# Filler products in opening and tail, checks moved beside late tiles, later rounds in layer 1 of a GNN kernel

**Profiler page.** One profiled execution on the slowest core, in us unless ns is written; L12 is line 12 of the kernel. 1 busy time (PEld: TensorE's weight loads), 2 busy tenths in 40 slices (PEclk: granted clock), 3 DMA queues, 4 the chain that ended last, 5 costly groups with the idle time before them and its releaser, 6 DMA issues.

```text
span 622.7 us, 9540 instructions
## 1 busy us (share of the span) xinstructions
PE 586.7 (94%) x3305; PEld 363.1 (58%) x3305; DVE 417.8 (67%) x1050; ACT 224.3 (36%) x582; POOL 358.2 (58%) x351
## 2 busy tenths in 40 slices
PE   5999999999999999999879999999999999999981
PEld 4766666666666668645434555568555555555540
DVE  3789988777777738768666546564357667766673
ACT  2546656565554534123213311024133233331110
POOL 4376677676767600278877776500577777765100
PEclk9999999999999999999989999999999999999995
DMA  5831233332323203432333333214344445443210
GB/s 162 262 117 17 68 97 111 85 95 77 94 83 98 84 8 119 160 94 85 93 87 96 100 100 101 68 32 180 117 118 137 136 134 152 128 134 100 76 33 22
DMA packets 28559, 63.21 MB, mean 102 GB/s; under 512 B 6671, under 2 KB 15626, under 8 KB 28506
## 3 DMA queue, kind: packets, MB, share of 16 engines
q0 software_dynamic: 15648, 40.78, 23.2%
q1 hardware_dynamic: 12570, 21.51, 10.6%
q10 hardware_dynamic: 288, 0.25, 0.2%
HBM read 49.49 MB, written 13.03 MB: 100 GB/s over the span
## 4 chain that ended last, share of the span: by engine, by line
PE 75%; issue 7%; POOL 5%; DVE 5%; DMA 4%; ACT 2%; POOLq 0%; SPq 0%
PE agg L680 41%; PE own L646 9%; PE agg L565 5%; POOL ring L500 5%; PE own L565 4%; PE turn L598 4%; PE agg L662 3%; PE mix L598 3%; PE turn L611 2%; DMA ring<-rows,rows_of 2%; PE turn L619 1%; PE mix L619 1%; ACT range_junk L868 1%; DMA features<-xt 1%; DMA counts<-pairs,counts 1%
## 5 line engine op out<-in xcount | busy, mean ns | idle before, releaser
L500 POOL DMA_INDIRECT ring<-rows,rows_of x300 | 316.4, 1055 | 192.5 <-issue 84.5
L680 PE MATMUL agg<-messages,counts 125*128 125x512 f16 x1500 | 403.0, 381 | 1.0 <-DVE messages L1000 0.9
L680 PEld LDWEIGHTS agg<-messages,counts 125*128 125x128 f16 x1500 | 141.3, 98 | 138.6 <-issue 10.6
L856 ACT ACTIVATE features<-turn,bias_t 128x125 f32<-128x125 f32 x100 | 31.1, 363 | 136.0 <-PE turn L611 136.0
L646 PE MATMUL own<-ws,features 128*125 128x256 f32 x300 | 79.5, 387 | 0.0
L1101 DVE TENSOR_TENSOR hot<-early 128x896 f16<-128x896 f16 (+1 forms) x80 | 53.6, 670 | 31.5 <-PE mix L598 30.8
L598 PE MATMUL turn<-hot 128*128 128x125 f16 x260 | 65.3, 259 | 3.6 <-DVE hot L1106 2.4
L1135 DVE TENSOR_REDUCE h<-agg 125x256 f32<-125x512 f32 x50 | 34.6, 691 | 50.0 <-PE agg L680 43.7
L646 PEld LDWEIGHTS own<-ws,features 128*125 128x125 f32 x300 | 55.5, 189 | 14.7 <-issue 3.5
L1106 DVE TENSOR_TENSOR hot<-early 128x375 f16<-128x375 f16 (+1 forms) x160 | 61.5, 427 | 0.0
L598 PE MATMUL mix<-hot 128*128 128x125 f16 x240 | 58.4, 249 | 0.0
(11 more groups left out here) (155 smaller groups left out, 539.3 us busy)
## 6 DMA issues: line engine op xcount, KB each, us to landing
ring<-rows,rows_of POOLq DMA_INDIRECT x300
rows<-messages SPq DMA_DIRECT2D x6, 768.0 KB, 4.1
out<-hot SPq DMA_DIRECT2D x25, 125.0 KB
hot<-x SPq DMA_DIRECT2D x16, 125.0 KB
features<-xt SPq DMA_DIRECT2D x5, 384.0 KB, 3.4
rows<-messages SPq DMA_DIRECT2D x3, 640.0 KB, 2.9
rows<-messages SPq DMA_DIRECT2D x3, 512.0 KB, 2.7
rows<-messages SPq DMA_DIRECT2D x3, 384.0 KB, 2.3
```

Of the source, the lines that this page charges most:

```text
L500: nc.gpsimd.indirect_dma_start(out=ring[:, n % RING, :], out_offset=None, in_=rows, in_offset=bass.IndirectOffsetOnAxis(ap=rows_of[:, ROUN ...
L680: ins = nc.tensor.matmul(agg_of(layer, pos)[:, :], counts[:, d, NP * of:NP * of + 128], messages[:, of, :], start=(q == 0), stop=(q == NT ...
L856: ins = nc.scalar.activation(halves(features_of(ORDERS[layer][pos]))[:, k, 0:NP], turn[0][:, k * NP:(k + 1) * NP], ACT.Relu, bias=bias_t[: ...
```

**Timings so far.**

- time, median of 3: 623.65 us (621.54 to 625.54)
- profiled execution: 624.51 us, its span 622.7 us
- TensorE matmul busy: 586.7 us (94%)
- VectorE busy: 417.8 us (67%)
- ScalarE busy: 224.3 us (36%)
- GpSimd busy: 358.2 us (58%)
- mean granted clock of TensorE: 0.987
- TensorE busy from 300 to 350 us: 44.92 of 50 us, granted clock 0.97
- TensorE busy from 600 us to the end: 6.82 us, granted clock 0.70

**Task.**

```python
for l in range(3):
    agg = segment_sum(h[src], dst, num_segments=n) * inv_deg      # mean over in-neighbours
    h = h @ W_self[l] + agg @ W_neigh[l] + bias[l]
    if l < 2:
        h = relu(h)
x = layernorm(x + h)
W = zeros((256, 256)).at[src, dst].set(edge_weight)               # pairs outside 256 x 256 are dropped
x = layernorm(x + x @ W)
```

**Patch.**

1. VectorE clears `h_mem` at the start, and TensorE multiplies that memory three times into the bank `mix`, which nobody reads, before it waits for the first weights. In the tail, nine products of `counts` and `messages` go unread into `agg[0]` between the last but one `mix_h` and the last `turn_h`.
2. The checks run on VectorE beside the tiles 15 and 16 of layer 2, and their one product on TensorE within tile 16, into spare columns of `own`. GpSimd loads the flag before it waits for the last stores; the other engines load it at their end, as before.
3. Rounds of layer 1 are due by `73 - 190` in place of `70 - 120`.
4. `make_hot(5)` stands before `make_hot_d(0)`, and ScalarE's queue loads its half of the first weights before `heads`.

Products after which rounds 1 to 13 of layer 1 stand, by the half tile (0 is the first half of the first dense tile), worked out from `plan`: before 3, 4, 5, 7, 9, 11, 11, 13, 14, 15, 17, 18, 20; after 3, 5, 6, 8, 9, 11, 12, 13, 14, 17, 19, 19, 20. Round 25 stands at half 37 in both.

```diff
-    return max(0, min(ALL_ROUNDS, ((half + 1) * 70 - 120) // 100 if layer == 1 else ((half + 1) * 76 - 130) // 100))
+    return max(0, min(ALL_ROUNDS, ((half + 1) * 73 - 190) // 100 if layer == 1 else ((half + 1) * 76 - 130) // 100))
...
+CHECKS_AT = 15
...
-        def if_general(engine, body):
-
+        def load_flag(engine):
             engine.wait_ge(general_ok, 1)
-            flag = engine.value_load(general[0:1, 0:1], min_val=0, max_val=1)
+            return engine.value_load(general[0:1, 0:1], min_val=0, max_val=1)
+
+        def if_general(engine, flag, body):
             with engine.If(flag > 0):
                 engine.wait_ge(special_done, 1)
                 body()
...
+            flag = load_flag(pool)
             pool.wait_ge(out_stored[0], 16 * 13)
             pool.wait_ge(out_stored[1], 16 * 12)
             nc.gpsimd.memset(one, 0.0).then_inc(special_done, 1)
...
+                    if layer == 2 and q == 11 and d == CHECKS_AT + 1:
+                        pe.wait_ge(checks_ok, 1)
+                        nc.tensor.matmul(own_of(2, pos)[0:1, D:D + 9], small_all[:, 45:46], small_all[:, 43:52],
+                                         start=True, stop=True).then_inc(checked, 1)
...
+            def keep_busy(stationary, moving, bank, times):
+
+                for _ in range(times):
+                    nc.tensor.matmul(bank[:, 0:512], stationary, moving, start=True, stop=True)
+
+            pe.wait_ge(h_cleared, 1)
+            keep_busy(h_mem[:, 0:128], h_mem[:, 0:512], mix, 3)
             pe.wait_ge(wn_in, 32)
...
             mix_h(NT - 2)
+            keep_busy(counts[:, 0, 0:128], messages[:, 0, :], agg[0], 9)
             turn_h(2, NT - 1)
             mix_h(NT - 1)
-
-            pe.wait_ge(checks_ok, 1)
-            nc.tensor.matmul(turn[1][0:1, 0:9], small_all[:, 45:46], small_all[:, 43:52], start=True, stop=True
-                             ).then_inc(checked, 1)
...
+            act.dma_start(wn[:, 1, :], neigh_w[0][:, 1, :]).then_inc(wn_in, 16)
             act.dma_start(heads_i, heads.rearrange("(a r) -> a r", a=1).broadcast_to([128, HEADS])
                           ).then_inc(heads_in, 16)
-            act.dma_start(wn[:, 1, :], neigh_w[0][:, 1, :]).then_inc(wn_in, 16)
...
+            v.memset(h_mem[:, :], 0.0).then_inc(h_cleared, 1)
             dve.wait_ge(thr_ok, 1)
...
+            make_hot(5)
             make_hot_d(0)
-            make_hot(5)
             find_row(2)
...
+            def check_all():
...
+            def decide(pos):
+                dve.wait_ge(checked, 1)
+                dve.wait_ge(agg_ok, 2 * NT + pos + 1)
+                sums = own_of(2, pos)[0:1, D:D + 9]
...
+                v.tensor_copy(general[0:1, 0:1], small[0:1, 46:47]).then_inc(general_ok, 1)
...
             for pos in range(NT):
+                if ORDERS[2][pos] == NGATHER + CHECKS_AT:
+                    check_all()
+                if ORDERS[2][pos] == NGATHER + CHECKS_AT + 1:
+                    decide(pos)
                 make_h(2, pos).then_inc(own_read, 1)
```

More of the change, by code:

```diff
@@ L330, in build @@
             sem("late_ok"), sem("edges_ok"), sem("edges_turned"), sem("factor_ok"), sem("scattered"), sem("w1_ok"))
-        over_ok = sem("over_ok")
+        over_ok, h_cleared = sem("over_ok"), sem("h_cleared")
         var_ok, root_ok, mixed, out_ok = (
@@ L555, in general_path @@
                             bounds_check=N - 1, oob_is_err=False).then_inc(g_hot_rows, 16)
-            if_general(pool, general_path)
+            if_general(pool, flag, general_path)
         @block.tensor
@@ L810, in general_path @@
                             ins.then_inc(g_prod, 1)
-            if_general(pe, general_path)
+            if_general(pe, load_flag(pe), general_path)
         @block.scalar
         def _(act):
+            act.dma_start(wn[:, 1, :], neigh_w[0][:, 1, :]).then_inc(wn_in, 16)
             act.dma_start(heads_i, heads.rearrange("(a r) -> a r", a=1).broadcast_to([128, HEADS])
                           ).then_inc(heads_in, 16)
-            act.dma_start(wn[:, 1, :], neigh_w[0][:, 1, :]).then_inc(wn_in, 16)
             def hi_of(layer, pos):
@@ L984, in general_path @@
                 act.wait_ge(g_stored, 16 * NT * LAYERS)
-            if_general(act, general_path)
+            if_general(act, load_flag(act), general_path)
         @block.vector
@@ L1307, in add_bias @@
                 v.tensor_tensor(x_slot(pos), x_slot(pos), bias_row, ALU.add).then_inc(xb_ok, 1)
+            def check_all():
+                dve.wait_ge(temps_done, 1)
+                dve.wait_ge(range_seen, 2 * len(RANGE) * LAYERS)
+                step(v.tensor_reduce(small[:, 42:43], over[:, :], AX.X, ALU.max))
+                step(v.scalar_tensor_tensor(out=small[:, 43:44], in0=small[:, 42:43], scalar=0.0, in1=small[:, 41:42],
+                                            op0=ALU.is_gt, op1=ALU.add))
+                step(v.tensor_reduce(small[:, 44:45], degree[:, :], AX.X, ALU.add))
+                step(v.tensor_reduce(small[:, 51:52], degree[:, 0:NGATHER], AX.X, ALU.add))
+                v.memset(small_all[:, 45:46], 1.0).then_inc(checks_ok, 1)
+            def decide(pos):
+                dve.wait_ge(checked, 1)
+                dve.wait_ge(agg_ok, 2 * NT + pos + 1)
+                sums = own_of(2, pos)[0:1, D:D + 9]
+                step(v.tensor_scalar(small[0:1, 46:47], sums[:, 1:2], float(E), None, ALU.not_equal))
+                step(v.tensor_scalar(small[0:1, 47:48], sums[:, 0:1], 0.0, None, ALU.is_gt))
+                step(v.tensor_tensor(small[0:1, 46:47], small[0:1, 46:47], small[0:1, 47:48], ALU.max))
+                step(v.tensor_reduce(small[0:1, 47:48], sums[:, 6:8], AX.X, ALU.add))
+                step(v.tensor_scalar(small[0:1, 47:48], small[0:1, 47:48], sums[:, 8:9], None, ALU.not_equal))
+                step(v.tensor_tensor(small[0:1, 46:47], small[0:1, 46:47], small[0:1, 47:48], ALU.max))
+                v.tensor_copy(general[0:1, 0:1], small[0:1, 46:47]).then_inc(general_ok, 1)
             dve.wait_ge(bias_row_in, 16)
@@ L1322, in _ @@
             finish(NT - 1)
[L1324 to L1339, removed]
             def general_path():
@@ L1424, in general_path @@
                     one.start, one.k = one.base, 0
-            if_general(dve, general_path)
+            if_general(dve, load_flag(dve), general_path)
 _OUT = (N, D)
```

**Estimate beforehand.** TensorE, busy 94% of the span, was taken to set the pace; 2.3 + 0.6 + 3.5 + 0.5 + 1.3 = 8.2 us less, from 623.65 to 615.5 us, range 611.5 to 619.5.

**After the run.** New time over old: 0.9914, so faster.

| | before | after |
|---|---|---|
| time, median | 623.64 us (6 runs) | 618.77 us (617.92 to 620.2, 6 runs) |
| ratio, 95% interval | | 0.9914 [0.9888, 0.9941] |
| span of the profiled execution | 622.7 us | 616.7 us |
| its time | 624.51 us | 618.55 us |

The kernel became 0.9% faster, 4.9 us.

The account below looks back on a forecast made before the run.

Parts of the forecast that it names:

- the opening's clock: Opening: three wide products on cleared memory use up TensorE's slow stretch before data lands; twelve products give 2.6 us, 2.3 taken.
- the order of the one-hots: Opening: making the sixth set of one-hots before the degree one-hots cuts a 1.41 us wait; 0.6 us taken.
- layer 1: Layer 1's gathered rounds: the 2.96 us wait and slow products after it should go, the wait before stays or grows; 3.5 us.
- the tail's filler: Tail: nine unread products before the last mix bring it from 1.53 us to about 1.03; 0.5 us.
- the flag: End: loading the flag after the last store's landing is saved, an estimated 1.3 of the 7.2 us that follow.
- The checks beside late tiles: Late tiles: the checks cost about 2.5 us of VectorE, which has slack there.
- The other side: Longer kept-round wait lowers the clock, later rounds catch up with GpSimd, checks delay a tile: 625 us; within 1% had 0.31.

**Why the prediction was right, and where its sizes were off.**

The forecast was 615.5 us (611.5 to 619.5), 8.2 us less: 2.3 for the opening's clock, 0.6 for the order of the one-hots, 3.5 for layer 1, 0.5 for the tail's filler and 1.3 for the flag. Measured were 618.77 us, 4.9 us or 0.9% less: inside the range and faster, as forecast, but with 60% of the gain, and on the side of 1% that had been given 0.31 and not 0.66. The terms below are read from two profiled executions that lie 6.1 us apart.

That the time fell inside the range is partly luck. The five terms gave 4.9 us of the 6.1 in the traces; the other 1.2 are pieces that the forecast did not price (0.6 from data that lands earlier, 0.3 each in layers 0 and 2), and without them the time would have been near 620 us, just outside.

- **The main cause: TensorE is warm when the first data lands.** Three unread f32 products of 512 columns on cleared memory start at 1.46 us, and the first real products run at the full rate. With these products alone taken out of the changed kernel it took 621.08 us in place of 618.77. With equal starts of the first message (5.95 and 5.97 us) the first transposes of the keys came at 20.59 in place of 17.73 us, and the 2.9 us stayed to the end. The forecast had 2.3 us for the opening's clock, from twelve instructions at 0.43 instead of 0.215 us. That step held, and gave a little more: TensorE paces the message phase, and VectorE's search for the windows followed it in full.
  The Trainium skill, in "TensorE: Matmul & The Clock Gate", "Wait — 56ns, not 53.3ns?", gives the distance of back-to-back products as the columns over 1.2 GHz cold, and over 2.4 GHz plus 2.5 ns warm. The halving from 0.43 to 0.215 us agrees.

- **Data that lands earlier: put at nothing by the forecast, 0.6 us measured in the traces.** Even without the filler the first transposes of the keys came 0.62 us earlier than in the kernel before, because the features landed at 5.8 us and not at 6.6. The change loads ScalarE's half of the first weights before `heads`: that half landed at 3.2 to 3.3 us in the five profiled kernels with this order and at 6.08 to 6.44 us in the three with the old one, and the first message's data was complete at 5.85 us at the latest against 6.08 at the earliest. Beside the filler the order can count for little: with `heads` first again the kernel took 618.83 us in place of 618.77, since the filler ran longer than the data took.

- **Making the sixth one-hots before the degree one-hots: 0.6 us forecast, about 0.1 measured by itself.** The wait of 1.41 us became waits of 0.50 and 0.63 us; VectorE has the same work to do, and the degree one-hots delay the next set. In the traces the shift grew by only 0.1 us there. The order may have another worth: the profiled execution of the kernel before with only the opening's filler added (621.15 us) still had the long wait (1.42 us), the clock fell after it from 35.2 to 38.6 us, and 1.5 us of the opening's gain were lost. The kernel before had the same wait and no such fall, so this is possible and not shown.

- **The rounds of layer 1: 3.5 us forecast, 1.1 measured. This is the term that was most mis-sized.** In the kernel before, two rounds of gathered rows in a row waited, 1.20 and then 2.96 us. The forecast said that the first would wait as long or longer, which it did (1.86 us), and that the second, placed two half tiles later, would no longer wait, which held too. What failed was to credit the removed wait and the slow products after it almost in full. GpSimd's supply bounds later rounds as well: it issues a gather in 1.39 us, 36 in 50 us both before and after, and four make a round. With TensorE earlier, rounds 14, 17 and 20, which had not waited, waited 1.57, 0.36 and 0.42 us; the waits fell only from 6.3 to 4.8 us. The clock still fell, now after the 1.86 us wait, and cost 1.7 us as 19 products took 5.83 in place of 4.26 us. With the old schedule put back alone the kernel took 619.74 us, and the 1.1 us were gone from layer 1. With the gathers of layer 1 left out (its sums of five tiles are then not the reference's) it took 611.68 us, with no wait for rows and no fall of the clock: some 7 us are held by the supply, and a schedule of the same 25 rounds moved 1.1 of them.

- **The tail's filler: 0.5 us forecast, 0.4 measured against the kernel before.** The last mix took 1.13 in place of 1.53 us. Its worth depends on when the clock falls: with the tail put back as it was, the clock fell before the mix, which took 2.07 us.

- **The flag: 1.3 us forecast, 0.4 measured.** The forecast took all that GpSimd does between the last store's landing and its last drain as saved. GpSimd went from its release to its last drain in 0.47 us in place of 1.30, so 0.8 us were saved. But the store's landing came 0.5 us later (3.10 in place of 2.63 us after its issue). A likely reason is that ScalarE and VectorE now branch just before and while it is under way, so that instruction fetches share the DMA engines with it: three instruction packets lie in its time. With the tail put back as it was (619.64 us), the release took 2.62 us again and no instruction packet lay there. All eight profiled kernels divide this way (3.02 to 3.10 us with the new tail, 2.62 to 2.67 with the old), but the fetches were not tested apart from the rest of the tail. Of the 7.2 us after the store, the load was 0.52 and the drain, which stays, 5.70. The trace's records of GpSimd, start in us, took ns, operation:

```
before 615.474  520 TENSOR_LOAD
before 616.025  196 FUSED_REGOPS
before 616.795 5697 DRAIN
after  610.738 5697 DRAIN
```

  The drain is the same in both.

  The Trainium skill, in "Runtime: NRT & Kernel Launch", "Instruction fetch mechanics", says that a taken branch whose target is not in the pages at hand forces a DMA fetch. The instruction packets beside the store fit this.

- **The checks beside late tiles cost next to nothing, as forecast.** VectorE had the slack. TensorE waited 0.45 us for the checks' last input; by the last mix layer 2 had gained 0.28 us, against 0.44 with the tail put back as it was, so they cost some 0.2 us.

- **The other side**, the forecast's own account of how nothing might be left (a long wait lowers the clock, later rounds catch up with GpSimd, the checks hold up a tile), came true in its first two parts. They ate most of layer 1's term, but could not touch the opening, which had gained its 3 us before.

**What to carry to other kernels.**

Where TensorE waits for its first data at the start, a few unread products on memory that is cleared at once can bring the clock up before the data comes, and the gain lasts if TensorE paces what follows. A filler that outlasts the data's landing holds up the first real product. Before crediting a wait that a later schedule removes, set the supply's rate beside the demand's for all that follows: with a supplier that issues without pause, a removed wait comes back at the next delivery. And a wait after which the clock falls costs twice, once itself and once at the lower clock after it, so waits are worth counting with the products behind them.

**What the runs showed of the hardware that was not expected.**

- Three products of the same shape, begun at 1.46 us, took 4.31 to 5.49 us in six kernels' profiles, the longer the later the clock rose, between 4.5 and 7.0 us. With a late rise the filler itself holds up the first message (6.75 us in place of 5.97), up to 0.8 us of its gain.
- A wait of 1.86 us in layer 1, and one of 1.42 us in the opening, were each followed by 3.41 us at the lower clock. A wait of 1.41 us at the same place of another run was not, nor were waits of 1.57 to 1.64 us in layer 1, one in each of seven profiled kernels.
- The last store of 125 KB released GpSimd 3.02 to 3.10 us after its issue where three instruction packets lay beside it, and 2.62 to 2.67 us after it where none did.
- GpSimd's drain at the end took 5697 ns in seven of the eight profiles and 5948 ns in that with 100 gathers fewer.
